# Attention step of a fused attention and mixture-of-experts layer: where the normalised features are turned, which PSUM banks are used, and which engine normalises x

## The diff under test

The transposes of the normalised features (`xf`) move from the end of step i to behind the k and q products of step i+1, with their copy to `xf_hi` on ScalarE behind the exponential and the subtraction that makes `xf_lo` on VectorE behind `low`. The turned attention output goes to `small_ps` instead of `turn_ps`, and the ranks go to `turn_ps` instead of `kg_ps`; the rank matmuls come last in a step. The output bias was added by two matmuls over one row each; now one matmul over 33 rows adds both parts, the high one in row 0 and the low one in row 32, picked by a matrix that is one in these two rows. x is normalised by four ScalarE activations (scale and bias) instead of four VectorE operations, and VectorE makes their bias, minus mean times scale, in one small operation. `sum_slots` moves behind `on`. The set-up code for the bias parts, the new tile `nmr` [128, 4] and its semaphore are left out below.

```diff
@@ -130,13 +130,15 @@
             bv_row = sb1("bv_row", [P, H])
-            bo_row = sb1("bo_row", [1, H])
-            bo_sum = sb1("bo_sum", [1, 1])
-            bo_c = sb1("bo_c", [1, H])
-            bo_hi = sb1("bo_hi", [1, H], F32R)
-            bo_lo = sb1("bo_lo", [1, H], F32R)
-            ones_row = sb1("ones_row", [1, P])
-            ones_r = sb1("ones_r", [1, P], F32R)
+            LO = 32
+            bo_row = sb1("bo_row", [LO + 1, H])
+            bo_sum = sb1("bo_sum", [LO + 1, 1])
+            bo_c = sb1("bo_c", [LO + 1, H])
+            bo_parts = sb1("bo_parts", [LO + 1, H], F32R)
+            pick_row = sb1("pick_row", [LO + 1, P])
+            pick = sb1("pick", [LO + 1, P], F32R)
             wr = sb1("wr", [P, E])
@@ -458,6 +461,14 @@
+                def normalise_x(b):
+                    act.wait_ge(S["nmr"], b)
+                    act.wait_ge(S["aT_ps"], b)
+                    for j in range(J):
+                        o = nc.scalar.activation(tile_of(xn, j), res[:, ds(b * N + j * H, H)], ACT.Identity,
+                                                 bias=nmr[:, j:j + 1], scale=rs[:, j:j + 1])
+                    o.then_inc(S["xn"], 1)
                 def turn_xn(b):
@@ -473,9 +484,12 @@
                                              accum_out=ksum[:, 0:1]).then_inc(S["exp"], 1)
+                    if route:
+                        act.wait_ge(S["xfT_ps"], r + 1)
+                        copy(xf_hi[:, ds(r * N, N)], turn_ps[:, :]).then_inc(S["xf_hi"], 1)
                     if project:
                         act.wait_ge(S["onT_ps"], n + 1)
-                        nc.scalar.activation(oa, turn_ps[:, :], ACT.Identity, bias=lnb[:, 0:1],
+                        nc.scalar.activation(oa, small_ps[:, :], ACT.Identity, bias=lnb[:, 0:1],
                                              scale=lng[:, 0:1]).then_inc(S["oa"], 1)
@@ -501,9 +515,11 @@
                                              scale=1.0).then_inc(S["silu_q"], 1)
+                    if ahead:
+                        normalise_x(i + 1)
                     if isinstance(i, int) and i == 0:
                         act.wait_ge(S["bo_centred"], 1)
-                        nc.scalar.activation(bo_hi[:, :], bo_c[:, :], ACT.Copy).then_inc(S["bo_hi"], 1)
+                        nc.scalar.activation(bo_parts[:, :], bo_c[:, :], ACT.Copy).then_inc(S["bo_hi"], 1)
                         for k in range(2):
@@ -525,9 +541,6 @@
                         silu(m, c + 3)
-                    if project:
-                        act.wait_ge(S["xfT_ps"], n + 1)
-                        copy(xf_hi[:, ds(n * N, N)], turn_ps[:, :]).then_inc(S["xf_hi"], 1)
                     if isinstance(i, int) and i == B - 2:
@@ -538,8 +551,8 @@
-                act.wait_ge(S["setup_dve"], 2)
-                nc.scalar.activation(ones_r[:, :], ones_row[:, :], ACT.Copy).then_inc(S["bo_hi"], 1)
+                act.wait_ge(S["setup_dve"], 4)
+                nc.scalar.activation(pick[:, :], pick_row[:, :], ACT.Copy).then_inc(S["bo_hi"], 1)
                 act.wait_ge(S["bg_ready"], 1)
@@ -602,13 +618,20 @@
-                def normalise_x(b, q):
-                    v.wait_ge(S["rs12"], b + 1)
-                    need(v, S["aT_ps"], b)
+                def normalise_first():
+                    v.wait_ge(S["rs12"], 1)
                     for j in range(J):
-                        o = v.tensor_scalar(tile_of(xn, j), res_tile(b, j), mean_of(mv[q], j), rs[:, j:j + 1],
+                        o = v.tensor_scalar(tile_of(xn, j), res_tile(0, j), mean_of(mv[0], j), rs[:, j:j + 1],
                                             ALU.subtract, ALU.mult)
                     o.then_inc(S["xn"], 1)
+                def shift_of_x(b, q):
+                    v.wait_ge(S["rs12"], b + 1)
+                    need(v, S["xn"], b)
+                    means = mv[q][:, :].rearrange("p (j s) -> p j s", s=2)[:, :, 0]
+                    v.scalar_tensor_tensor(out=nmr[:, :], in0=means, scalar=-1.0, in1=rs[:, 0:J],
+                                           op0=ALU.mult, op1=ALU.mult).then_inc(S["nmr"], 1)
@@ -675,8 +698,8 @@
                     v.wait_ge(S["rank_ps"], r + 1)
-                    v.tensor_scalar(fits[:, :], kg_ps[:, 0:J * E], float(CAP), None, ALU.is_lt)
-                    v.tensor_tensor(place[:, :], kg_ps[:, 0:J * E], expert_base[:, :],
+                    v.tensor_scalar(fits[:, :], turn_ps[:, 0:J * E], float(CAP), None, ALU.is_lt)
+                    v.tensor_tensor(place[:, :], turn_ps[:, 0:J * E], expert_base[:, :],
                                     ALU.add).then_inc(S["place"], 1)
@@ -689,6 +712,11 @@
+                def split_xf(r):
+                    v.wait_ge(S["xf_hi"], r + 1)
+                    v.tensor_tensor(xf_lo[:, ds(r * N, N)], turn_ps[:, :], xf_hi[:, ds(r * N, N)].bitcast(F32),
+                                    ALU.subtract).then_inc(S["xf_lo"], 1)
                 def output_weights():
@@ -714,12 +742,16 @@
                                         ALU.add).then_inc(S["kbias"], 1)
+                    if late:
+                        split_xf(r)
                     if routed:
                         logit_distance(r - 1)
                         low(m if q == 1 else m - 1, 2 if q == 1 else CS // 2 + 2)
                     if isinstance(i, int) and i > B:
                         low(m, 3)
+                    if route and not late:
+                        split_xf(r)
                     if project:
@@ -780,11 +812,11 @@
                     if ahead and not opening:
-                        normalise_x(i + 1, 1 - q)
+                        shift_of_x(i + 1, 1 - q)
                     if isinstance(i, int) and i == 0:
                         v.wait_ge(S["bo_hi"], 2)
-                        v.tensor_tensor(bo_lo[:, :], bo_c[:, :], bo_hi[:, :].bitcast(F32),
-                                        ALU.subtract).then_inc(S["setup_dve"], 1)
+                        v.tensor_tensor(bo_parts[LO:LO + 1, :], bo_c[LO:LO + 1, :],
+                                        bo_parts[LO:LO + 1, :].bitcast(F32), ALU.subtract).then_inc(S["setup_dve"], 1)
                         centre_sd()
@@ -867,8 +899,6 @@
                         hidden(m, c + 3)
-                    if route and not late:
-                        sum_slots(r)
                     if attend:
@@ -877,16 +907,12 @@
                     if route and not late:
+                        sum_slots(r)
                         write_slots(r, q)
-                    if project:
-                        v.wait_ge(S["xf_hi"], n + 1)
-                        v.tensor_tensor(xf_lo[:, ds(n * N, N)], turn_ps[:, :], xf_hi[:, ds(n * N, N)].bitcast(F32),
-                                        ALU.subtract).then_inc(S["xf_lo"], 1)
                 v.wait_ge(S["ident"], 9)
                 stats_of_x(0, 0, 1)
                 moments_of_x(0, 0).then_inc(S["ve12"], 1)
-                normalise_x(0, 0)
+                normalise_first()
                 v.wait_ge(S["wg_psum"], 1)
@@ -949,14 +975,14 @@
                     pe.wait_ge(S["xn"], b + 1)
-                    need(pe, S["oa"], b - 1)
+                    need(pe, S["xf_lo"], b - 2)
                     need(pe, S["xnT"], b)
                     transposes(turn_ps, xn).then_inc(S["xnT_ps"], 1)
                 def logits(r, after):
                     pe.wait_ge(S["xf_lo"], r + 1)
                     need(pe, S["tanh_g"], after)
-                    need(pe, S["place"], r)
+                    need(pe, S["lg"], r)
                     hi, lo = xf_hi[:, ds(r * N, N)], xf_lo[:, ds(r * N, N)]
@@ -965,7 +991,7 @@
                     need(pe, S["takenb"], r)
-                    rank, chosen = je(kg_ps[:, 0:J * E]), je(mask[:, :])
+                    rank, chosen = je(turn_ps[:, 0:J * E]), je(mask[:, :])
                     mm(rank, onesb[:, :], takenb[:, :].rearrange("p (o e) -> p o e", o=1).broadcast_to([P, J, E]),
@@ -993,23 +1019,29 @@
                         need(pe, S["tanh_g"], i)
-                        need(pe, S["place"], r)
+                        need(pe, S["lg"], r)
                         mm(kg_ps[:, :], wqkv[:, H:2 * H], xn_t[:, :], start=True, stop=True).then_inc(S["k_in"], 1)
                         need(pe, S["silu_q"], i)
                         mm(q_ps[:, :], wqkv[:, 0:H], xn_t[:, :], start=True, stop=True).then_inc(S["q_in"], 1)
-                    if isinstance(i, int) and i == 2:
-                        pe.wait_ge(S["s_lo_done"], 3)
-                        pe.wait_ge(S["xf_lo"], 1)
+                    if route:
+                        pe.wait_ge(S["xf"], r + 1)
+                        need(pe, S["place"], r)
+                        transposed_rows(turn_ps, xf[q]).then_inc(S["xfT_ps"], 1)
                     if isinstance(i, int) and i == 1:
-                        pe.wait_ge(S["setup_dve"], 8)
+                        pe.wait_ge(S["setup_dve"], 10)
                     if late:
```

(39 more changed lines are left out.)

## The computation

```python
x = x + layernorm(attn(layernorm(x)))
x = x + layernorm(ffn(layernorm(x)))

def attn(x):                       # 16 heads of 8 features
    q, k, v = split(x @ w_qkv.T + b_qkv)
    q = silu(q); k = softmax(k, axis=tokens)
    out = q @ (k.T @ v)            # per head
    out = layernorm(out) * ln_g + ln_b
    gate = sigmoid((x @ w_g1.T + b_g1) @ w_g2.T + b_g2)
    return (out * gate) @ w_out.T + b_out

def ffn(x):                        # T = 8192 tokens, 8 experts
    probs = softmax(rmsnorm(x) @ router_w.T)
    # the 2 best experts of each token, up to a capacity of 1280 tokens each
    routed = sum over experts of w * (silu(xg @ rg) * (xg @ ru)) @ rd
    shared = (silu(x @ sg) * (x @ su)) @ sd
    return shared + routed
```

## The kernel as it stood

| what | value |
|---|---|
| median of 3 runs | 738.36 us (736.47 to 738.8) |
| profiled execution | 740.87 us, span 738.8 us |
| mean granted clock of TensorE | 0.959 of full speed |
| busy over the span: TensorE, VectorE, ScalarE, GpSimd | 650.0, 579.8, 453.6, 433.0 us |
| first stage | from 0 to about 385 us |

### One profiled run, no edit

The page is one execution under the profiler, slowest core; times in us unless marked ns, Lnnn a source line. Parts: engine busy times, 40 slices in busy tenths (PEclk is TensorE's granted clock), DMA queues, the critical chain, the costliest instruction groups (busy, mean ns, idle before and its releaser), DMA issues. The chain is left out here.

```text
span 738.8 us, 13588 instructions
## 1 busy us (share of the span) xinstructions
PE 650.0 (88%) x3284; PEld 493.3 (67%) x3284; DVE 579.8 (78%) x1920; ACT 453.6 (61%) x1111; POOL 433.0 (59%) x389
## 2 busy tenths in 40 slices
PE   4668999999999899997739999999999599999992
PEld 2445666676666566665528888888887488777771
DVE  5658998889888899877718777787875278999995
ACT  2646676776777676764417666666665266666662
POOL 3524778777777777787721676676766433333332
PEclk9779999999999999999959999999999799999997
DMA  7701222122221500000021333213310022222231
GB/s 237 286 15 49 68 73 73 72 72 68 67 69 42 188 7 7 8 9 5 4 80 30 102 101 106 87 63 105 96 50 28 29 90 79 92 85 85 89 106 61
DMA packets 29865, 55.12 MB, mean 75 GB/s; under 512 B 6370, under 2 KB 13522, under 8 KB 29826
## 3 DMA queue, kind: packets, MB, share of 16 engines
q1 hardware_dynamic: 23170, 44.11, 18.4%
q0 software_dynamic: 6656, 10.57, 4.1%
HBM read 26.16 MB, written 31.78 MB: 78 GB/s over the span
## 5 line engine op out<-in xcount | busy, mean ns | idle before, releaser
L368 POOL DMA_INDIRECT slot_x<-a_wide,a_slot_now x128 | 134.3, 1049 | 61.4 <-issue 36.6
L1129 POOL DMA_INDIRECT routed_y<-y_rows,dest x80 | 90.9, 1136 | 27.0 <-issue 25.9
L1240 ACT ACTIVATE gated<-bank 128x512 f32<-128x512 f32 (+1 forms) x96 | 50.6, 527 | 66.3 <-PE bank L1423 49.8
L356 POOL TENSOR_TENSOR a_rs<-a_ve,mhalf 128x4 f32<-128x4 f32 (+1 forms) x52 | 67.1, 1291 | 38.2 <-DVE a_ve L774 22.3
L1338 DVE TENSOR_TENSOR hid<-gated,bank 128x512 f32<-128x512 f32 (+1 forms) x96 | 57.2, 595 | 38.4 <-PE bank L1423 32.4
L1631 POOL TENSOR_TENSOR t_h_lo<-t_hid,t_h_hi 128x512 fp32r<-128x512 f32 x24 | 33.7, 1403 | 67.9 <-ACT t_h_hi L1575 67.9
L1421 PE MATMUL bank<-xt_hi,w_lo 128*128 128x512 f32 (+1 forms) x192 | 71.5, 372 | 1.4 <-DVE xt_lo L1329 1.4
L1580 ACT ACTIVATE t_gated<-bank 128x512 f32<-128x512 f32 x64 | 38.0, 593 | 53.6 <-PE bank L1746 52.4
L1301 POOL TENSOR_TENSOR h_lo<-hid,h_hi 128x512 fp32r<-128x512 f32 (+1 forms) x32 | 32.7, 1020 | 64.7 <-ACT h_hi L1247 64.3
L1422 PE MATMUL bank<-xt_lo,w_hi 128*128 128x512 f32 (+1 forms) x192 | 69.4, 361 | 0.0
L1423 PE MATMUL bank<-xt_hi,w_hi 128*128 128x512 f32 (+1 forms) x192 | 69.4, 361 | 0.0
(11 more groups left out here) (212 smaller groups left out, 1958.1 us busy)
## 6 DMA issues: line engine op xcount, KB each, us to landing
routed_y<-shared SPq DMA_DIRECT2D x16, 512.0 KB
routed<-routed_y SPq DMA_DIRECT2D x16, 512.0 KB, 3.5
slot_x<-a_wide SPq DMA_DIRECT2D x10, 524.0 KB, 6.6
xg<-slot_x SPq DMA_DIRECT2D x16, 262.0 KB, 2.7
res<-x SPq DMA_DIRECT2D x16, 256.0 KB, 3.0
out<-fin SPq DMA_DIRECT2D x16, 256.0 KB, 2.0
slot_x<-a_wide,a_slot_now POOLq DMA_INDIRECT x128
raw<-rg SPq DMA_DIRECT2D x8, 256.0 KB, 3.0
```

The lines of the kernel that those rows point to most:

```text
L356: g.tensor_tensor(dst[:, 0:width], src[:, 0:width], mhalf[:, 0:width], ALU.pow).then_inc(S[done], 1)
L368: g.indirect_dma_start(out=slot_x, out_offset=bass.IndirectOffsetOnAxis(ap=slot_now[q][:, c:c + 1], axis=0), in_=row_of(xf[q], c % J), in_ ...
L1129: g.indirect_dma_start(out=routed_y, out_offset=bass.IndirectOffsetOnAxis(ap=dest[k][:, j:j + 1], axis=0), in_=y_rows[k % 2][:, j * H:(j + ...
```

## Timing with the edit

Run time went up by 2.0%.

The changed kernel took 752.70 us (median of 4, 751.55 to 753.62) against 738.58 us for the kernel before beside it (median of 4). The ratio on record is 1.0205, 95% interval 1.0178 to 1.0231 (the two medians alone give 1.019): slower by 14 us, and above the range of 717 to 737 us.

A forecast was written before the change was run, and what follows sets the result against it. TensorE and VectorE together were taken to set the pace of a full attention step, VectorE capping the gain. Saving 0.8 us over 14 full steps, 11 us, plus 1 us in the others gave 726 us, range 717 to 737 us.

The forecast's parts named there:

- 0.8 us saved in each full step: Attention stage: gain taken for each of 14 full steps, 11 us, with 1 us more in the other steps.
- ScalarE takes them just where it idled 1.44 us: ScalarE before its copy of xn_t: the normalisation of x would fit where the engine idled 1.44 us a step.
- VectorE can return its 1.0 us: VectorE, each step: with 2.0 us of slack it caps the gain, returning 1.0 us, hardly TensorE's 1.6 + 0.3 us.
- VectorE was nearly full: Full attention step: VectorE busy 54.06 of 60 us, setting the pace with TensorE, with only 2.0 us slack a step.
- The size of the four operations: Normalisation of x: VectorE loses four passes, 1.11 us, for one small one; ScalarE takes them.
- The bias pass: Output bias on TensorE: one pass of 0.39 us goes.
- TensorE's waits, 24.7 us or 1.6 us a step: TensorE's longest waits for VectorE in the attention stage, 24.7 us in all, about 1.6 us a step; the change acts on each.
- The mask's wait: TensorE waiting for VectorE's expert mask, 15.5 us; the last down product would fill it, with the ranks placed behind.
- the three waits: TensorE waiting for the mask 15.5 us, xf_lo before the attention output is turned 5.4 us, normalised features 3.8 us.
- The prediction's own rival: Exponential, xf_hi, oa, turned keys become TensorE's wait, costing 0.6 us over 14 steps, 8 us: 747 us; slower given 0.11.

## Afterwards

### Why the prediction was wrong

The forecast was 726 us, from 0.8 us saved in each full step; the kernel took 752.70 us, 2% slower than before (738.58 us), and a full step became 1.3 us longer.

**The main cause is the normalisation of x on ScalarE.** With only this put back on VectorE the changed kernel took 743.3 us instead of 752.7; with only this done to the kernel before, 746.3 us instead of 739.4. It is 7 to 9 of the 14 us. In the full steps its mechanism is order, not load. ScalarE works through its list in order, and the four operations, 1.65 us, stood ahead of the SiLU of the shared expert's second chunk. VectorE waited 0.6 us for that SiLU in each step, and everything behind it, up to the expert mask, came 0.7 us later. Put behind that SiLU, with x turned one chunk later too, the same work took 740.6 us against 737.8, and a full step 20.26 us against 20.27. The 2.7 us that this kernel still loses lie outside the full steps, and their cause is open.

**"ScalarE takes them just where it idled 1.44 us" was the step that failed.** The gap was real, ahead of the copy of the turned x (`xn_t`), but the operations were not put into it. They were put two operations earlier, ahead of the copy `h_hi` and the SiLU. A wait of one operation in the list is no free place for another that stands before it. Nor could they simply have gone into the gap: there ScalarE waited for TensorE to turn the very x that they normalise, so x had to be turned later with them, as in the run that put them right behind the SiLU.

**"VectorE can return its 1.0 us" failed too.** VectorE saved the 1.1 us and waited 0.98 us in their place for GpSimd's power of the variance, which comes after ScalarE's sums of squares and was on time before only because VectorE was still normalising x. The engine's busy time fell from 54.1 to 48.3 us of 60 and no step became shorter. That VectorE was nearly full did not mean that each of its passes was on the path.

**The size of the four operations was wrong.** They were priced at their 1.11 us on VectorE; ScalarE needs 1.65 us, 0.48 us for one. The Trainium skill, "ScalarE: Activation LUTs", in "What ACT_TABLE_LOAD costs", gives 186 ns plus 0.833 ns a column, 93 ns more for each per-partition operand, and 93 ns of overlap: an estimate of 0.479 us for one with scale and bias, and 1.64 us for four. The trace agrees. The bias pass was priced at its 0.39 us; from the turned keys to the projection only 0.2 us went (1.85 us for 2.05).

**TensorE's waits, 24.7 us or 1.6 us a step, were taken as time to be won.** The mask's wait fell from 15.5 to 3.3 us, and TensorE then waited 19.9 us for `oa`, ScalarE's scaled and shifted attention output. With features and ranks in their old places the changed kernel took 751.3 us, no different within the intervals. The path between the mask and the next projection ran through VectorE's and ScalarE's lists, and TensorE only waited at another place. The sum was also a little high for a full step: from 90 to 330 us, about twelve steps, the three waits were 16.6 us, 1.4 us a step.

**The prediction's own rival was right in its second half.** It said that the stretch of exponential, `xf_hi`, `oa` and turned keys would become TensorE's wait, and gave 747 us. It did become the wait, but the place of the `xf_hi` copy was paid for by a gain ahead of it. In every second step the maximum of k starts 0.5 us sooner behind the mask, since `xf_lo` is no longer ahead of it (3.68 us for 4.16), and the `xf_hi` copy takes just this 0.5 us back: `oa` starts 5.86 us behind the mask in both kernels. What is lost comes behind it: the keys are turned 6.78 us behind the mask instead of 6.24, because they wait for `oa`, which now shares their bank. One bias pass less gives back 0.2 us, which leaves 8.63 for 8.29 us from the mask to the projection. In the steps between, another 0.45 us went ahead of the maximum of k, where the trace shows no releaser. With the bank of the turned output changed alone, the kernel before took 740.8 us instead of 737.8, so the shared bank is a second cause, 3 us of the 14 by itself.

How the full steps share the loss can be read from the traces. These are means of eight steps, from the output projection near 75 us to the one near 240, of one execution of each kernel:

| kernel | projection to mask | mask to next projection | step |
|---|---|---|---|
| before | 11.98 us | 8.28 us | 20.27 us |
| before, x normalised by ScalarE | 12.70 us | 8.26 us | 20.95 us |
| before, x normalised by ScalarE, behind the SiLU | 12.01 us | 8.25 us | 20.26 us |
| before, turned output in the other bank | 11.67 us | 8.87 us | 20.54 us |
| changed, x normalised by VectorE | 11.97 us | 8.81 us | 20.78 us |
| changed, features and ranks in their old places | 12.66 us | 8.76 us | 21.42 us |
| changed, `oa` ahead of the `xf_hi` copy | 12.87 us | 8.33 us | 21.20 us |
| changed | 12.73 us | 8.80 us | 21.53 us |

The normalisation costs 0.7 us ahead of the mask and nothing behind it; the kernels with the shared bank lose 0.5 to 0.6 us behind the mask, except the one that makes `oa` ahead of the copy; that one took 750.5 us, which the intervals do not part from 752.7. Alone, the bank wins 0.3 us of this back ahead of the mask, and in the changed kernel it does not. Over the full steps this is about the 4 us by which the 7 us of the normalisation and the 3 us of the bank fall short of the 14. Why those 0.3 us are not won there was not tested: the single bias pass and the place of the slot sum were never changed alone.

### What to carry to other kernels

Before work is moved to an idle engine, find what stands behind the new place in that engine's list and who waits for it; the idle gap that the profile shows counts only if the work goes into the gap itself. Work taken from a nearly full engine wins only down to its next wait: look for the releaser of the operation right behind it, and see when that was done. A bank that is shared by two results makes the second wait for the reader of the first, so compare the new reader with the wait that goes.

### What the runs showed of the hardware

One ScalarE operation on 128x128 float32 with scale and bias from a tile took 0.48 us and four in a row 1.65 us, where four VectorE operations of the same size and with two such operands took 1.11 us. One float32r matmul over 33 rows with 512 columns took 0.49 us, as much as one over a single row (0.50 us, the first of the two bias passes), so both bias parts went in the time of the first. The second pass over one row, right behind the first, had taken 0.39 us, and from the start of the bias to the start of the projection the saving was 0.24 us (0.42 for 0.66).
